# Shares of a top-2 expert layer: split into two parts in token layout, with all steps of the kernel placed anew

**Profiler page.** One profiled execution on the slowest core, in us unless ns is written; L12 is line 12 of the kernel. 1 busy time (PEld: TensorE's weight loads), 2 busy tenths in 40 slices (PEclk: granted clock), 3 DMA queues, 4 the chain that ended last, 5 costly groups with the idle time before them and its releaser, 6 DMA issues.

```text
span 268.4 us, 4812 instructions; the slowest of 8 cores (258.6 to 268.4 us)
## 1 busy us (share of the span) xinstructions
...
## 2 busy tenths in 40 slices
PE   3989999799979989899879998999999999997995
...
DVE  0563767891256855548876899998998998979563
ACT  0664953241682533756735657666575775574661
POOL 5730300780011005445773546356365565364410
PEclk9999999859996555589997999999999999999999
...
GB/s 112 250 312 292 206 2 1 1 2 0 0 2 0 0 2 0 76 129 161 242 226 131 172 112 234 168 272 225 150 189 234 218 183 204 205 199 269 103 272 110
...
## 3 DMA queue, kind: packets, MB, share of 16 engines
...
## 4 chain that ended last, share of the span: by engine, by line
PE 38%; POOL 25%; issue 23%; DVE 5%; DMA 4%; ACT 3%; SPq 1%; POOLq 0%; DVEq 0%
POOL rstd L1455 7%; PE ps L657 5%; POOL xp L1473 4%; PE ps L628 4%; PE ps L557 4%; POOL shares L1465 4%; PE ps L603 4%; PE ps L1301 4%; PE ps L1282 3%; POOL share L1496 3%; PE ps L564 2%; DMA prob<-rows 2%; POOL pick L1490 2%; PE ps L810 2%; DMA xp<-in_x 2%
## 5 line engine op out<-in xcount | busy, mean ns | idle before, releaser
L1352 ACT ACTIVATE ps<-ps,b 128x448 f32<-128x448 f32 x112 | 63.1, 605 | 29.8 <-PE ps L1282 29.8
L1282 PE MATMUL ps<-us,w 64*128 64x448 f32 x224 | 61.7, 583 | 0.6 <-DVE prob L1437 0.6
L1301 PE MATMUL ps<-prob,w 128*64 128x448 f32 x224 | 50.8, 556 | 1.5 <-DVE prob L1437 1.5
L1437 DVE TENSOR_TENSOR prob<-ps,early 128x448 f32<-128x448 f32 x56 | 33.7, 614 | 7.5 <-ACT ps L1352 7.5
L1282 PEld LDWEIGHTS ps<-us,w 64*128 64x128 f32 x224 | 23.5, 187 | 26.9 <-issue 19.8
L1437 DVE TENSOR_TENSOR prob<-ps,prob 128x448 f32<-128x448 f32 x56 | 33.5, 614 | 1.2 <-ACT ps L1352 1.0
...
L1301 PEld LDWEIGHTS ps<-prob,w 128*64 128x64 f32 x224 | 13.1, 135 | 20.4 <-issue 12.9
L1455 POOL TENSOR_TENSOR rstd<-varr,misc 112x8 f32<-112x8 f32 x14 | 23.2, 1654 | 1.1
L603 PE MATMUL ps<-center,xp 128*112 128x128 f32 x112 | 17.8, 316 | 6.1 <-DMA center<-in_k_center 4.1
L1125 DVE TENSOR_REDUCE negmax<-ps 128x2 f32<-128x474 f32 x32 | 19.9, 645 | 4.9 <-PE ps L557 4.3
L1479 POOL TENSOR_TENSOR top<-top 112x8 f32<-112x8 f32 x14 | 2.8, 202 | 43.3 <-DVE pick L1399 43.3
(10 more groups left out here) (130 smaller groups left out, 406.8 us busy)
## 6 DMA issues: line engine op xcount, KB each, us to landing
...
```

The source lines that it names most:

```text
L1282: pe.matmul(bank(P_Z[u % 4], 128, CHUNK), w1[r, 128 * e:128 * e + 128], us[r, c % RING, :], start=True, stop=True).then_inc(z_ready, 1)
L1301: pe.matmul(ps[C * b:C * b + C, P_Y, 0:CHUNK], w2[:, e, :], hidc[:, u % HIDC, :], start=False, stop=(e == EPAIRS - 1), skip_group_check=Tr ...
L1352: act.activation(z, z, ACT.Gelu, bias=b1[:, u // 2:u // 2 + 1]).then_inc(hid_ready, 1)
L1437: dve.tensor_tensor(hidc[:, u % HIDC, :], bank(P_Z[u % 4], 128, CHUNK), weights[c % 2][:, u, :], ALU.mult).then_inc(hidc_ready, 1)
```

**Old kernel.**

- time, median of 3 runs: 273.38 us (272.21 to 275.16)
- the profiled execution: its own time: 270.21 us
- its span (core 5, the slowest): 268.4 us
- spans of the 8 cores: 258.6 to 268.4 us
- PE, PEld, DVE, ACT, POOL busy: 92%, 55%, 71%, 55%, 41%

**Task.**

```python
t = _to_tokens(x)                       # 32 images, 56*56 tokens of 64 channels
tokens = _ln_t(t)
logits = tokens @ router_w.T
probs = softmax(logits, axis=-1)
rw, re = top_k(probs, 2)
rw = rw / jnp.maximum(rw.sum(-1, keepdims=True), 1e-12)
combine = zeros((N, E)).at[arange(N)[:, None], re].set(rw)   # the shares
out = tokens
for e in range(8):
    h = gelu(tokens @ w1[e] + b1[e], approximate=False)
    y = h @ w2[e] + b2[e]
    out = out + combine[:, e:e + 1] * y
x = _from_tokens(t + out, x)
```

**Change tried.** The share tile grows from 72 to 80 columns in token layout: POOL writes the whole share once (16 columns for each of the four tiles of 112 tokens), then a rounded copy twice (the high part), then the difference twice (the low part). The transposes bring all 80 to rows; the 64 rows for the bias matmul come out split, and the step on rows is gone, with its semaphore. The rows that are stored come from rows 64 to 79. Apart from this, all lists of steps (PE, ACT, DVE, POOL, SP; first list, body and tail) are written anew. Shown are the POOL list and parts of the bodies and tails; the others change in the same manner.

```diff
-SHARE_COLS = 72
+SHARE_COLS = 80
...
 ORDER_POOL = [
-    ("convm", 0), ("convm", 1), ("round", 0), ("attention_constants", 0), ("conv_small", 1, 0), ("expert_weights", 0),
-    ("conv_small", 1, 1), ("conv_small", 1, 2), ("conv_small", 1, 3), ("conv_small", 1, 4), ("conv_small", 1, 5),
-    ("conv_small", 1, 6), ("resize_made", 0), ("conv_small", 1, 7), ("conv_small", 1, 8), ("onorm", 0, 0),
-    ("onorm", 0, 1), ("scale", 0), ("gap", 0), ("expert_shares", 0), ("split_shares", 0), ("scale", 1), ("gap", 1),
-    ("expert_shares", 1), ("residual", 0), ("scale", 2), ("gap", 2), ("split_shares", 1), ("expert_shares", 2),
-    ("residual", 1), ("residual", 2), ("scale", 3), ("onorm", 1, 0), ("onorm", 1, 1), ("gap", 3), ("split_shares", 2),
-    ("expert_shares", 3), ("residual", 3), ("scale", 4), ("gap", 4), ("expert_shares", 4), ("split_shares", 3),
-    ("scale", 5), ("split_shares", 4), ("gap", 5), ("expert_shares", 5), ("scale", 6), ("residual", 4), ("gap", 6),
-    ("split_shares", 5), ("expert_shares", 6),
+    ("convm", 0), ("convm", 1), ("attention_constants", 0), ("expert_weights", 0), ("resize_made", 0), ("round", 0),
+    ("conv_small", 1, 0), ("conv_small", 1, 1), ("conv_small", 1, 2), ("conv_small", 1, 3), ("conv_small", 1, 4),
+    ("conv_small", 1, 5), ("conv_small", 1, 6), ("conv_small", 1, 7), ("conv_small", 1, 8), ("onorm", 0, 0),
+    ("onorm", 0, 1), ("scale", 0), ("gap", 0), ("expert_shares", 0), ("residual", 0), ("scale", 1), ("gap", 1),
+    ("expert_shares", 1), ("scale", 2), ("gap", 2), ("residual", 1), ("expert_shares", 2), ("scale", 3),
+    ("onorm", 1, 0), ("onorm", 1, 1), ("gap", 3), ("expert_shares", 3), ("residual", 2), ("scale", 4), ("gap", 4),
+    ("expert_shares", 4), ("residual", 3), ("scale", 5), ("gap", 5), ("expert_shares", 5),
 ]
...
 BODY_PE = [
-    ("resize", 5), ("back", 4), ("first", 2, 3), ("first", 3, 0), ("centre2", 5), ("second", 2, 1), ("second", 2, 2),
-    ("rows", 4), ("second", 2, 3), ("first", 3, 1), ("first", 3, 2), ("open", 3), ("second", 3, 0),
+    ("second", 2, 0), ("resize", 5), ("back", 4), ("first", 2, 3), ("first", 3, 0), ("centre2", 5), ("rows", 4),
+    ("second", 2, 1), ("second", 2, 2), ("second", 2, 3), ("first", 3, 1), ("first", 3, 2), ("open", 3),
 ]
 BODY_ACT = [
-    ("gelu", 2, 2), ("gelu", 2, 3), ("gelu", 2, 4), ("gelu", 2, 5), ("tokens", 4), ("gelu", 2, 6), ("tanh", 4),
-    ("gelu", 2, 7), ("pair", 4), ("square2", 5), ("gelu", 3, 0), ("gelu", 3, 1), ("shares", 4),
+    ("tanh", 4), ("pair", 4), ("tokens", 4), ("gelu", 2, 6), ("gelu", 2, 7), ("gelu", 3, 0), ("square2", 5),
+    ("shares", 4), ("gelu", 3, 1), ("gelu", 3, 2), ("gelu", 3, 3), ("gelu", 3, 4), ("gelu", 3, 5),
 ]
...
 BODY_POOL = [
-    ("scale", 5), ("residual", 3), ("gap", 5), ("split_shares", 4), ("expert_shares", 5),
+    ("residual", 2), ("scale", 4), ("gap", 4), ("expert_shares", 4),
 ]
 BODY_SP = [
-    ("out", 1), ("spread", 3, 0), ("spread", 3, 1), ("spread", 3, 2), ("store", 4), ("spread", 3, 3),
+    ("spread", 4, 2), ("spread", 4, 1), ("store", 5), ("out", -2), ("spread", 4, 3), ("spread", 5, 0),
 ]
...
 TAIL_POOL = [
-    ("residual", 12), ("residual", 13), ("split_shares", 13),
+    ("residual", 11), ("scale", 13), ("gap", 13), ("expert_shares", 13), ("residual", 12), ("residual", 13),
 ]
 TAIL_SP = [
-    ("spread", 12, 0), ("spread", 12, 3), ("spread", 12, 1), ("spread", 12, 2), ("store", 13), ("spread", 13, 0),
-    ("spread", 13, 1), ("spread", 13, 2), ("spread", 13, 3), ("out", 10), ("out", 11), ("out", 12), ("out", 13),
+    ("spread", 13, 2), ("spread", 13, 1), ("out", 11), ("out", 9), ("spread", 13, 3), ("out", 12), ("out", 7),
+    ("out", 10), ("out", 8), ("out", 13),
 ]
...
         pick = sb("pick", [TILE, 8, 2 * TILES, EXPERTS])
         share = sb("share", [TILE, TILES, SHARE_COLS])
-        exact = sb("exact", [32, RING, CHUNK])
+        exact = sb("exact", [SHARE_COLS, RING, CHUNK])
         shares = sb("shares", [64, RING, CHUNK], F32R)
         sums = sb("sums", [128, 2, 4 * NQ // 32])
...
-                elif s[0] == "split_shares":
-                    split_shares(s[1])
...
         def open_sum(c):
             pe = nc.tensor
             after(pe, y_ready, c)
-            after(pe, shares_split, c + 1)
+            after(pe, shares_ready, c + 1)
             if c == 0:
                 pe.wait_ge(b2_made, 3)
             pe.matmul(bank(P_Y, 128, CHUNK), b2s[:, :], shares[:, c % RING, :], start=True, stop=False,
...
             act = nc.scalar
             after(act, shtr_ready, c + 1)
             after(act, stored, 32 * (c - 2))
-            act.activation(exact[:, c % RING, :], bank(P_FC, 32, CHUNK), ACT.Copy).then_inc(exact_ready, 1)
+            act.activation(exact[64:SHARE_COLS, c % RING, :], ps[64:SHARE_COLS, P_FC, 0:CHUNK],
+                           ACT.Copy).then_inc(exact_ready, 1)
             act.activation(shares[:, c % RING, :], bank(P_FC, 64, CHUNK), ACT.Copy).then_inc(shares_ready, 1)
 
 
...
                                ALU.pow).then_inc(rstd2_ready, 1)
 
 
-        def split_shares(c):
-
-
-            pool = nc.gpsimd
-            after(pool, shares_ready, c + 1)
-            low = slice(0, 32)
-            pool.tensor_tensor(shares[low, c % RING, :], exact[low, c % RING, :], shares[low, c % RING, :].bitcast(F32),
-                               ALU.subtract).then_inc(shares_split, 1)
-
-
         def add_tokens(c):
             pool = nc.gpsimd
             p, at = chunk_at(c)
...
                                    top[:, 2 + r, :].unsqueeze(2).broadcast_to(wide), ALU.mult).then_inc(part_steps, 1)
             after(pool, part_steps, 2 * c + 2)
             after(pool, shtr_ready, c)
-            each = [pick[:, 4 + r, :, :].rearrange("p (j b) e -> p j (b e)", b=2).unsqueeze(2)
-                    .broadcast_to([TILE, TILES, 4, 2 * EXPERTS]) for r in range(2)]
-            pool.tensor_tensor(share[:, :, 0:64].rearrange("p j (k n) -> p j k n", k=4), each[0], each[1],
-                               ALU.add).then_inc(share_ready, 1)
+            each = [pick[:, 4 + r, :, :].rearrange("p (j b) e -> p j (b e)", b=2) for r in range(2)]
+            whole = share[:, :, 64:SHARE_COLS]
+            pool.tensor_tensor(whole, each[0], each[1], ALU.add).then_inc(share_steps, 1)
+
+
+            after(pool, share_steps, 2 * c + 1)
+            twice = whole.unsqueeze(2).broadcast_to([TILE, TILES, 2, 2 * EXPERTS])
+            low, high = (share[:, :, 32 * n:32 * n + 32].rearrange("p j (k n) -> p j k n", k=2) for n in range(2))
+            pool.tensor_copy(high.bitcast(F32R), twice).then_inc(share_steps, 1)
+            after(pool, share_steps, 2 * c + 2)
+            pool.tensor_tensor(low, twice, high, ALU.subtract).then_inc(share_ready, 1)
 
 
...
-            pool.memset(share[:, :, 64:SHARE_COLS], 0.0).then_inc(zeroed, 1)
-            pool.wait_ge(zeroed, 5)
+            pool.wait_ge(zeroed, 4)
...
                 for b in range(2):
                     sp.dma_start(rows_dram[slot].rearrange("(e b) n -> b e n", b=2)[b],
-                                 exact[EXPERTS * b:EXPERTS * b + EXPERTS, c % RING, :]).then_inc(stored, 16)
+                                 exact[64 + EXPERTS * b:64 + EXPERTS * (b + 1), c % RING, :]).then_inc(stored, 16)
```

More of the change, by code:

```diff
@@ L155 @@
     ("exp", 1, 0, 0), ("exp", 1, 0, 1), ("score", 1, 1, 2), ("score", 1, 1, 3), ("exp", 1, 0, 2), ("exp", 1, 0, 3),
-    ("score", 1, 1, 4), ("exp", 1, 0, 4), ("exp", 1, 0, 5), ("score", 1, 1, 5), ("exp", 1, 0, 6), ("score", 1, 1, 6),
-    ("exp", 1, 0, 7), ("score", 1, 1, 7), ("resize", 0), ("shift", 1, 1), ("centre2", 0), ("exp", 1, 1, 0),
+    ("score", 1, 1, 4), ("score", 1, 1, 5), ("exp", 1, 0, 4), ("exp", 1, 0, 5), ("exp", 1, 0, 6), ("score", 1, 1, 6),
+    ("score", 1, 1, 7), ("resize", 0), ("shift", 1, 1), ("centre2", 0), ("exp", 1, 0, 7), ("exp", 1, 1, 0),
@@ L158 @@
     ("exp", 1, 1, 1), ("exp", 1, 1, 2), ("exp", 1, 1, 3), ("pv", 1, 0, 0), ("pv", 1, 0, 1), ("resize", 1), ("back", 0),
[L159 to L162, removed]
@@ L163 @@
-    ("open", 1), ("second", 1, 0), ("first", 1, 3), ("second", 1, 1), ("oproj", 1), ("back", 3), ("resize", 4),
+    ("exp", 1, 1, 4), ("exp", 1, 1, 5), ("rows", 0), ("centre2", 1), ("resize", 2), ("exp", 1, 1, 6), ("exp", 1, 1, 7),
+    ("pv", 1, 1, 0), ("pv", 1, 1, 1), ("open", 0), ("back", 1), ("first", 0, 0), ("centre2", 2), ("first", 0, 1),
+    ("rows", 1), ("second", 0, 0), ("first", 0, 2), ("first", 0, 3), ("resize", 3), ("back", 2), ("second", 0, 1),
+    ("second", 0, 2), ("centre2", 3), ("first", 1, 0), ("first", 1, 1), ("rows", 2), ("first", 1, 2), ("second", 0, 3),
@@ L164 @@
+    ("first", 1, 3), ("open", 1), ("second", 1, 0), ("second", 1, 1), ("oproj", 1), ("back", 3), ("resize", 4),
     ("first", 2, 0), ("centre2", 4), ("first", 2, 1), ("rows", 3), ("second", 1, 2), ("second", 1, 3), ("resize", 5),
     ("first", 2, 2), ("first", 2, 3), ("open", 2), ("second", 2, 0), ("second", 2, 1), ("back", 4), ("first", 3, 0),
```

(88 more changed lines are left out.)

78 lines of the change are left out of this document (27 added, 51 removed).

**Effect.** Change in run time: -4.9%.

| | before | after |
|---|---|---|
| time, median | 272.88 us (272.21 to 275.16) | 262.43 us (259.58 to 264.76) |
| ratio to before | | 0.9512, 95% interval 0.9377 to 0.9646 |
| the profiled execution: time, span of the slowest core | 270.21, 268.4 us | 263.99, 262.2 us |
| spans of the 8 cores | 258.6 to 268.4 us | 251.5 to 262.2 us |
| DVE, POOL busy, whole span | 190.5, 108.9 us | 184.3, 98.3 us |

The account below looks back on a forecast made before the run. The prediction took TensorE to bound the kernel from about 130 us on. From 273.4 us it took 0.7 for POOL's saving and 2.0 for the entry, giving 270.7 us, with a range of 265.5 to 276.

Parts of the forecast that it names:

- The rhythm of the body stays, since TensorE is busy for 40.00 of 40 us: Body: TensorE is the bound at full clock and the matmuls nearly unchanged, so POOL's saving there is worth nothing.
- POOL saves 0.7 us a chunk, and 0.7 us of it counts in all: POOL's split and add: 1.85 us against 1.15 a chunk, counting only in the entry and at the end, 0.7 us.
- A better entry lifts the clock of the slow cores, 2 us: Entry, 90 to 130 us: new placing packs TensorE better, giving slow cores a fifth of the 9.8 us span gap.
- The tail gives nothing: Tail: it still waits for the spread rows of the last chunk, 6.44 us, so nothing was counted.
- The way to the slower side: the outputs left for the tail: Tail: seven of fourteen stores queue ahead of the last; with entry holes, 277 us; slower by over 1%: chance 0.22.

**Why the prediction missed: the body was not bound by TensorE.**

The main cause of the gain is a collision between POOL and VectorE that the new POOL list happens to end. Before, the residual add of an older chunk (128x448) stood ready behind the 1.65 us power on POOL (112x8, part of the normalisation). A small VectorE step of the choice of experts, with two inputs in SBUF, that came beside the power took 1.20 us instead of 0.23, and a later one 0.46 instead of 0.22: 1.2 us in six of the 14 chunks, and 1.7 in a seventh. In the one body chunk of before that escaped, the next chunk followed after 9.38 us instead of 10.60; in the changed kernel it is 9.36. With nothing but a wait added that holds the residual until VectorE is past those steps, the kernel before took 262.98 us (ratio 0.9688); with nothing but the residual put behind the scaling again, the changed kernel took 272.12 us. The change itself measured 262.43 against 272.88 us.

Step by step:

- **The rhythm of the body stays, since TensorE is busy for 40.00 of 40 us.** This step failed, and most of the miss comes from it. The five chunks from 4 to 9 took 51.81 us before and 47.09 after, with TensorE "busy" throughout in both, but on one core with 234 matmul instructions in 40 us before and 261 after. VectorE, busy for 37.0 of 40, held TensorE back, and 1.2 us of its time in a stalled chunk were stall, recorded as busy. The prediction asked neither why a product of 64 elements per partition had a mean of 0.6 us nor what POOL did at that time.
- **POOL saves 0.7 us a chunk, and 0.7 us of it counts in all.** The saving was nearly right, though the copy took a third less than forecast: 0.32, 0.29 and 0.455 us for the three new steps, against 0.29, 0.43 and 0.43 forecast, so POOL saves 0.78 us (1.85 less 1.06). The worth was not right: with this split alone in the old lists the kernel took 275.08 us (ratio 1.0128, interval 0.9989 to 1.0266), so no gain is shown. The three steps stand ahead of the transposes, 0.34 us longer than the one add (1.06 less 0.72), where the split on rows stood behind them.
- **A better entry lifts the clock of the slow cores, 2 us.** It did not: the granted clock from 90 to 130 us, mean of the 8 cores, was 0.74 before and 0.75 after. The two cores from which the term was taken (0.67 and 0.84) do not keep these levels: in the kernel before with only the body's residual held, so with the same entry, they had 0.81 and 0.63. The first sum of experts for chunk 1 starts at 142.7 to 146.4 us in three traces with the old entry and at 145.3 to 146.1 in four with the new, so no gain of the entry is shown. That this term pointed the same way as the measured gain is luck.
- **The tail gives nothing.** It gave 2.7 us from chunk 9 to 13 (34.92 to 32.21). With the residual held in the kernel before, 1.7 of them were there (33.21), as much as the two stalled steps of chunk 13 lost; the other 1.0 came with the new lists, and no run parts them further.
- **The way to the slower side: the outputs left for the tail.** It cost nothing: the last output was issued 2.4 us ahead of the end of the span before (265.98 of 268.4, core 5) and after (255.96 of 258.4).

A rival that looked as good in the traces: before, the output of a chunk was issued ahead of the next spreads, and the first weighting behind the stalled VectorE step also waits for these. With the spreads put first the kernel took 270.97 us, ratio 1.0003 (0.9945 to 1.0061), so this order is worth nothing.

The Trainium skill, SBUF — State Buffer, section Who interferes with whom, says that a VectorE instruction with two SBUF inputs contends with a GpSimd (POOL) instruction that reads SBUF, and, under Summary: rules for kernel authors, that the second to issue is blocked until the first has finished. For the residual itself the traces agree: a VectorE step that started inside it at 188.67 us ended at 189.13, the residual at 189.05. For the power alone they do not: beside it the small VectorE step takes 0.23 us, and where it is stalled it is free again 0.4 us before the power ends. In all chunks but one, what decided was whether the residual stood ready behind.

What stays open: why the VectorE step is stalled at all before the residual has started (that POOL begins to fetch for the next instruction would fit, but no run shows it), and why chunk 10 escaped in the kernel before, on every core, and did not where the residual was put back into the changed kernel, nor with the split in token layout alone. It was not that the residual was late there: what it waits for had been done 14.8 us ahead of the power, as in chunks 8 and 9, which stalled.
